# One-hots ahead of weight splits, seven split slots, and softmax sums on TensorE in a graph network kernel

### What does this kernel compute?

```python
h = jnp.maximum(_layernorm(x, axis=-1), 0.0)
feat = jnp.concatenate([n_f[edge_src], n_f[edge_dst]], axis=1)      # n_f is h
e_hh = jax.nn.relu(feat[:E_HH] @ W_hh + b_hh)                       # the same for oo and ho
logit = (e_f @ W_a + b_a)[:, 0]
m = jax.lax.stop_gradient(jax.ops.segment_max(logit, edge_dst, num_segments=N))
ex = jnp.exp(logit - m[edge_dst])
alpha = ex / den[edge_dst]                                          # den: segment sum of ex
z_f = jax.ops.segment_sum(alpha[:, None] * n_f[edge_src], edge_dst, num_segments=N)
nf2 = jnp.concatenate([n_f, z_f], axis=1)
out = x + concat([relu(nf2[:NH] @ W_hn + b_hn), relu(nf2[NH:] @ W_on + b_on)])
```

### What was edited?

POOL makes the one-hots of the first ten tiles as soon as the sorted edges are there, ahead of the low parts of HO_D and HH. From HH on, chunks use seven split slots (three taken from a buffer of the oo edges) instead of four; highs and lows of HH and FILL are placed at other tiles of the loop, and six units of W_hh instead of four go ahead of it. One low part (FILL+13) goes from POOL to DVE. In the softmax, the sum over the three edge types and the division by the total are done by fp32 matmuls that also transpose, with a diagonal of the inverse sums made by ACT; they stand ahead of the last pair of FILL chunks. ACT copies alpha after four highs of ON_Z, where it was after eight and one of HN_Z. One FILL product stands ahead of the last scatter.

```diff
+        MORE = SPLIT + 3
+        more = ([(few_slots[:, i, :], few_slots[:, i + 3, :]) for i in range(3)]
+                + [(w_hi[:, i, :], w_lo[:, i, :]) for i in range(SPLIT)])
+        late = ([more[(FILL - HH + i) % MORE] for i in range(MORE)]
+                + [(table_slots[:, i, :], table_slots[:, i + 4, :]) for i in range(4)])
...
-        HH_UNITS, HH_FIRST = 4 * KC, 4
+        HH_UNITS, HH_FIRST = 4 * KC, 6
...
-            low_parts(HO_D)
-            for n in range(HH, HH + SPLIT):
-                low_part(n)
...
-            late = {hh_at(2 * i): HH + i for i in range(SPLIT, 2 * KC)}
-            early_fill = {hh_end + 10 + 4 * i: FILL + i for i in range(6)}
-            for t in range(ST):
+            for t in range(RING):
                 hots(t)
-                if t in late:
-                    low_part(late[t])
-                if t in early_fill:
-                    low_part(early_fill[t])
-            for n in range(FILL + 6, FILL + 2 * KC):
+            low_parts(HO_D)
+            for n in range(HH, HH + 4):
                 low_part(n)
+            low_after = {RING + 1 + 2 * i: HH + 4 + i for i in range(2 * KC - 4)}
+            low_after.update({RING + 25 + 3 * i: FILL + i for i in range(MORE)})
+            for t in range(RING, ST):
+                hots(t)
+                if t in low_after:
+                    low_part(low_after[t])
+            low_part(FILL + KC - 1)
+            low_parts(FILL + KC)
...
-            for n in range(HH, HH + 2):
+            for n in range(HH, HH + 4):
                 high_part(n)
             win_high(1, 1)
+            high_part(HH + 4)
             win_high(1, 0)
-            for n in range(HH + 2, HH + SPLIT):
-                high_part(n)
...
-            free_at = {HH + i: 2 * (i - SPLIT) + 1 for i in range(SPLIT, 2 * KC)}
-            high_at = {hh_at(u) + 1: n for n, u in free_at.items() if u >= HH_FIRST}
-            fill_at = {hh_end + 8 + 3 * i: FILL + i for i in range(EARLY)}
+            high_at = {1 + 2 * i: HH + 5 + i for i in range(2 * KC - 5)}
+            high_at.update({22 + 3 * i: FILL + i for i in range(MORE)})
...
-            high_parts(ON_Z)
-            high_part(HN_Z)
+
+            def over_sum(c):
+                act.wait_ge(sum_inverse, c + 1)
+                nc.scalar.activation(over_sums[:, c, :], ident[:, :], ACT.Copy, scale=small[:, 4, c:c + 1]).then_inc(over_ready, 1)
+
+            over_sum(0)
+            high_part(ON_Z)
+            over_sum(1)
+            for c in range(1, 4):
+                high_part(ON_Z + c)
             act.wait_ge(alphaT_done, 1)
             nc.scalar.copy(alphaT.rearrange("p c n -> p (c n)"), psum[:, 4, :]).then_inc(alphaT_ready, 1)
             for k in range(4):
+                high_part(ON_Z + 4 + k)
                 act.wait_ge(z_done, k + 1)
...
+            low_part(FILL + KC + 5)
             for c in range(NT):
                 dve.wait_ge(exp_done, c + 1)
...
-                own(nc.vector.reciprocal(small[:, 4, c:c + 1], small[:, 3, c:c + 1]))
-                own(nc.vector.tensor_tensor(soft[:, 2, 0:N], weights[:, 0, :], weights[:, 1, :], ALU.add))
-                own(nc.vector.tensor_tensor(soft[:, 2, N:2 * N], soft[:, 2, 0:N], weights[:, 2, :], ALU.add))
-                nc.vector.tensor_scalar(alpha[:, c, :], soft[:, 2, N:2 * N], small[:, 4, c:c + 1], None,
-                                        ALU.mult).then_inc(alpha_ready, 1)
+                nc.vector.reciprocal(small[:, 4, c:c + 1], small[:, 3, c:c + 1]).then_inc(sum_inverse, 1)
...
+            def alpha_transposed():
...
+                pe.wait_ge(counts_ready, 2)
+                for c in range(NT):
+                    pe.wait_ge(over_ready, c + 1)
+                    for s_tile in range(NT):
+                        for m in range(NTYPE):
+                            ins = nc.tensor.matmul(psum[:, 4, s_tile * N + c * P:s_tile * N + (c + 1) * P],
+                                                   soft[:, c, m * N + s_tile * P:m * N + (s_tile + 1) * P], over_sums[:, c, :],
+                                                   start=(m == 0), stop=(m == NTYPE - 1), skip_group_check=True)
+                ins.then_inc(alphaT_done, 1)
...
+                if c == KC - 2:
+                    alpha_transposed()
```

More of the change, by code:

```diff
@@ L115, in gnn_kernel @@
         src_hot = flat[:, 2816:2816 + RING * WIN].rearrange("p (q n) -> p q n", q=RING)
-        alpha = flat[:, 1536:1536 + NT * N].rearrange("p (c n) -> p c n", c=NT)
+        absent = flat[:, 1536:1536 + NT * N].rearrange("p (c n) -> p c n", c=NT)
+        over_sums = flat[:, 2048:2048 + NT * P].rearrange("p (c n) -> p c n", c=NT)
         soft = scratch[:, 1, :].rearrange("p (i n) -> p i n", i=3)
@@ L164, in gnn_kernel @@
          hot_ready, tr_done, hotT_half, hotT_ready, gather_done, logit_ready, scaled_ready, scatter_done,
-         packed_ready, counts_ready, exp_bias, exp_done, alpha_ready, alphaT_done, alphaT_ready,
+         packed_ready, counts_ready, exp_bias, exp_done, sum_inverse, over_ready, alphaT_done, alphaT_ready,
          z_done, z_hi, z_lo, first_complete, folded, summed_up, out_ready, out_saved) = [sem(s) for s in (
@@ L174, in gnn_kernel @@
              "hot_ready tr_done hotT_half hotT_ready gather_done logit_ready scaled_ready scatter_done "
-             "packed_ready counts_ready exp_bias exp_done alpha_ready alphaT_done alphaT_ready "
+             "packed_ready counts_ready exp_bias exp_done sum_inverse over_ready alphaT_done alphaT_ready "
              "z_done z_hi z_lo first_complete folded summed_up out_ready out_saved").split()]
@@ L189, in gnn_kernel @@
         few_slots = few[:, :].rearrange("p (i d) -> p i d", i=6)
[L190 to L194, removed]
+        MORE = SPLIT + 3
[3 more added lines that the diff above has]
+                + [(table_slots[:, i, :], table_slots[:, i + 4, :]) for i in range(4)])
+        LATE = len(late)
         def row(v):
@@ L203, in slot_of @@
         def slot_of(n):
-            if n < FILL:
+            if n < HH:
                 return w_hi[:, n % SPLIT, :], w_lo[:, n % SPLIT, :]
-            return late_hi[(n - FILL) % LATE], late_lo[(n - FILL) % LATE]
+            return more[(n - HH) % MORE] if n < FILL else late[(n - FILL) % LATE]
         def by_pool(n):
@@ L210, in by_pool @@
             return c in {HO_D: (1, 3, 5, 7), HH: range(KC), HH + KC: range(KC), FILL: range(KC),
-                         FILL + KC: range(KC), ON_Z: (1, 3, 5, 7), HN_Z: (1, 3, 5)}.get(s, ())
+                         FILL + KC: (0, 1, 2, 3, 4, 6, 7), ON_Z: (1, 3, 5, 7), HN_Z: (1, 3, 5)}.get(s, ())
         def low_taken(n):
@@ L401, in high_part @@
                 act.wait_ge(w_in[n % RAW], 16 * (n // RAW + 1))
-                if SPLIT <= n < FILL + SPLIT:
+                if SPLIT <= n < HH:
                     act.wait_ge(chunk_used, n + 1 - SPLIT)
-                elif FILL + SPLIT <= n < FILL + SPLIT + 3:
-                    act.wait_ge(hh_scaled, 1)
-                elif FILL + SPLIT <= n < FILL + LATE:
+                elif HH <= n < HH + 3:
+                    act.wait_ge(few_scattered, FEW - 1)
+                elif HH <= n < FILL + MORE:
+                    act.wait_ge(chunk_used, n + 1 - MORE)
+                elif FILL <= n < FILL + LATE:
                     act.wait_ge(gather_done, ST)
@@ L555, in scaled @@
                                      scale=logit[:, q:q + 1]).then_inc(scaled_ready, 1)
-            free_at = {HH + i: 2 * (i - SPLIT) + 1 for i in range(SPLIT, 2 * KC)}
-            high_at = {hh_at(u) + 1: n for n, u in free_at.items() if u >= HH_FIRST}
-            fill_at = {hh_end + 8 + 3 * i: FILL + i for i in range(EARLY)}
+            high_at = {1 + 2 * i: HH + 5 + i for i in range(2 * KC - 5)}
+            high_at.update({22 + 3 * i: FILL + i for i in range(MORE)})
+            assert all(t > hh_at(2 * (n - MORE - HH) + 1) for t, n in high_at.items() if 2 * (n - MORE - HH) >= HH_FIRST)
             transposed(0)
-            for n, u in free_at.items():
-                if u < HH_FIRST:
-                    high_part(n)
             for t in range(ST):
@@ L571, in _ @@
                     high_part(high_at[t])
-                if t in fill_at:
-                    high_part(fill_at[t])
                 if t == hh_end + 3:
@@ L594, in _ @@
                                p_block[WIN:P, :].rearrange("p (c j n) -> p j c n", c=NT, j=2)[:, j, :, :]).then_inc(counts_ready, 1)
-            for n in range(FILL + EARLY, FILL + 2 * KC):
+            for n in range(FILL + MORE, FILL + 2 * KC):
                 high_part(n)
-                if n == FILL + LATE + 1:
+                if n == FILL + LATE + 2:
                     for c in range(NT):
@@ L610, in _ @@
                 nc.scalar.copy(z1[:, two, 0, :], z_tile(k, 1)).then_inc(z_hi, 1)
[L611 to L614, removed]
+            high_parts(HN_Z)
             def fold_out(complete, bank, rows, cols):
@@ L926, in _ @@
```

(19 more changed lines are left out.)

### Where does the old version spend its time?

The page is one execution under the profiler, slowest core; times in us unless marked ns, Lnnn a source line. Parts: engine busy times, 40 slices in busy tenths (PEclk is TensorE's granted clock), DMA queues, the critical chain, the costliest instruction groups (busy, mean ns, idle before and its releaser), DMA issues.

```text
span 382.1 us, 5164 instructions
## 1 busy us (share of the span) xinstructions
PE 329.7 (86%) x1650; PEld 270.2 (71%) x1650; DVE 262.5 (69%) x360; ACT 201.9 (53%) x374; POOL 204.1 (53%) x260
## 2 busy tenths in 40 slices
PE   0699999899999992799999999969889899309995
PEld 0578988688888772588878888757667787208883
DVE  4798599488523495076766767877978789903594
ACT  3846453422131547368758765758887745232531
POOL 3910794000021175978888883357995499820640
PEclk9999999999999997799999999978999999858999
DMA  8854215341313253313331330011123055161453
GB/s 273 295 210 181 96 62 207 118 155 69 128 63 137 82 183 121 110 57 110 112 110 57 111 109 4 0 57 55 73 94 112 23 203 214 55 220 66 169 220 96
DMA packets 15043, 46.04 MB, mean 120 GB/s; under 512 B 1638, under 2 KB 1770, under 8 KB 15018
## 3 DMA queue, kind: packets, MB, share of 16 engines
q1 hardware_dynamic: 14682, 45.16, 33.1%
q0 software_dynamic: 336, 0.55, 0.4%
HBM read 44.65 MB, written 1.05 MB: 120 GB/s over the span
## 4 chain that ended last, share of the span: by engine, by line
PE 67%; DVE 14%; ACT 8%; POOL 4%; issue 3%; DMA 3%; SPq 0%; ACTq 0%
PE psum L1002 42%; PE psum L1202 15%; PE psum L1192 4%; POOL w_lo L334 3%; ACT w_hi L410 3%; DVE psum L719 3%; PE psum L1276 2%; PE psum L1098 2%; DMA w_raw<-in_L_gnn_W_hn 2%; ACT table L456 2%; DVE scratch L947 1%; DVE scratch L953 1%; DMA pairs<-in_x 1%; DVE scratch L954 1%; DVE scratch L952 1%
## 5 line engine op out<-in xcount | busy, mean ns | idle before, releaser
L719 DVE SCALAR_TENSOR_TENSOR psum<-psum,wa_row 128x1024 f32<-128x1024 f32 (+1 forms) x82 | 99.8, 1220 | 60.2 <-PE psum L1202 41.6
L334 POOL TENSOR_TENSOR w_lo<-w_raw,w_hi 128x1024 fp32r<-128x1024 f32 x30 | 74.1, 2477 | 105.2 <-ACT w_hi L410 105.2
L1202 PE MATMUL psum<-table,hotT 128*128 x300 | 90.8, 425 | 0.4 <-DVE psum L719 0.3
L410 ACT CAST w_hi<-w_raw 128x1024 fp32r<-128x1024 f32 x60 | 62.2, 1046 | 51.5 <-PE psum L1002 41.2
L1002 PE MATMUL psum<-w_hi,nfT_hi 128*128 128x512 f32 x192 | 63.8, 400 | 0.5 <-POOL w_lo L334 0.4
L1002 PE MATMUL psum<-w_lo,nfT_hi 128*128 128x512 f32 x192 | 62.7, 394 | 0.0
L1202 PEld LDWEIGHTS psum<-table,hotT 128*128 128x128 f32 x300 | 52.8, 193 | 10.9 <-issue 1.7
L1002 PE MATMUL psum<-w_hi,nfT_lo 128*128 128x512 f32 x176 | 57.5, 393 | 0.0
L548 ACT CAST hotT<-psum 64x256 fp32r<-64x256 f32 x75 | 27.3, 364 | 34.4 <-PE psum L1192 34.3
L1192 PE MATMUL psum<-ident,scratch 128*64 128x128 f32 x150 | 29.6, 280 | 16.1 <-POOL scratch L365 12.6
L1002 PEld LDWEIGHTS psum<-w_lo,nfT_hi 128*128 128x128 f32 x192 | 36.6, 191 | 8.1
(11 more groups left out here) (199 smaller groups left out, 429.5 us busy)
## 6 DMA issues: line engine op xcount, KB each, us to landing
w_raw<-in_L_gnn_W_oo SPq DMA_DIRECT2D x16, 512.0 KB, 4.2
w_raw<-in_L_gnn_W_ho SPq DMA_DIRECT2D x16, 512.0 KB, 3.1
w_raw<-in_L_gnn_W_hh SPq DMA_DIRECT2D x16, 512.0 KB, 3.7
w_raw<-in_L_gnn_W_hn SPq DMA_DIRECT2D x16, 512.0 KB, 3.3
w_raw<-in_L_gnn_W_on SPq DMA_DIRECT2D x16, 512.0 KB, 3.2
pairs<-in_x SPq DMA_DIRECT2D x2, 512.0 KB, 4.1
w_raw<-in_x SPq DMA_DIRECT2D x2, 512.0 KB, 4.7
wa_row<-in_L_gnn_W_a POOLq DMA_DIRECT2D x1, 512.0 KB, 4.9
```

Of the source, the lines that this page charges most:

```text
L334: tt(slot_of(n)[1], w_raw[:, n % RAW, :], slot_of(n)[0].bitcast(F32), ALU.subtract).then_inc(lo_pool, 1)
L410: nc.scalar.copy(slot_of(n)[0], w_raw[:, n % RAW, :]).then_inc(hi_ready, 1)
L719: return nc.vector.scalar_tensor_tensor(out=z, in0=z, scalar=0.0, in1=w, op0=ALU.max, op1=ALU.mult, accum_out=to)
L1202: ins = nc.tensor.matmul(pz[b][:, h * BANK:(h + 1) * BANK], hotT[:, b, a, :], win_rows[:, h * BANK:][:, bass.ds(at, BANK)], start=(a == DS ...
```

### What were the times without the change?

| what | us |
|---|---|
| median of 3 executions (lowest, highest) | 384.88 (383.49, 385.25) |
| the profiled execution, its own time | 383.9 |
| span of the profiled execution | 382.1 |
| PE, DVE, POOL, ACT busy | 329.7, 262.5, 204.1, 201.9 |
| POOL low part of a weight chunk (L334), mean | 2.477 |
| POOL one-hot (L364 or L365), mean; a tile takes two | 0.444 |
| ACT high part (L410), mean | 1.046 |

### What did the forecast say?

The prediction took the kernel's middle and end as bound by PE's waits on other engines' program order: 384.9 - 12.6 (one-hots) + 3.5 (new stalls) - 14.6 (softmax end) - 3 (clock) = 358.2 us, range 350 to 367.

### What happened to the run time?

New time over old: 0.9496, so faster.

The changed kernel takes 365.36 us (median of 4 executions, 363.73 to 366.25); the kernel before, run beside it on the same chip, took 384.71 us. The ratio is 0.9496, with a 95% interval of 0.9472 to 0.9521: 5.0% or 19.4 us faster.

A forecast was written before the change was run, and what follows sets the result against it.

The forecast's parts named there:

- 14.6 us of waits gone at the softmax end: Softmax end: PE's waits of 5.6 us for alpha and 9.0 us for ACT's copy of alpha both go.
- 12.6 us of waits for one-hots gone: Edge loop: PE's waits for POOL's one-hots, 9.3 us ahead of the loop and 3.3 us inside, all go.
- 3.5 us of new stalls in the edge loop: First chunks: POOL's fifth W_hh low part stands behind scatter-gated one-hots; 3 to 4 us of stalls, then none.
- 3 us of clock: Behind the gaps that go, the lower clock (0.86 and 0.94 in the stage table) is spared: 3 us.
- 5.6 us (PE waiting for alpha): Softmax: three DVE steps per half leave the chain, PE sums instead, ready before the fill product ends; 5.6 us go.
- 9.0 us (PE waiting for ACT's copy): Softmax end: ACT's copy of alpha, queued behind nine weight highs, no longer stands behind late highs; 9.0 us go.
- 12 x 0.11 = 1.3 us: Softmax: PE's alpha sums take 12 matmuls of 0.11 us each, 1.3 us in place of 1.1.
- The feared other side: Edge loop: low parts behind scatter-gated one-hots stall PE about 2.7 us at each of twelve chunks, 388 us; slower 0.03.
- The 9.3 us wait ahead of the loop: Ahead of the edge loop: PE's first transpose waits 9.3 us for POOL's one-hots, queued behind four W_hh low parts; it goes.
- the condition that the forecast named: Last products: the forecast time holds as long as W_on and W_hn arrive in time for a PE 14 us sooner.

### Why was the prediction right, and where it was not?

The forecast was 358 us, between 350 and 367; measured were 365.36 us, near the upper end. It counted 14.6 us of waits gone at the softmax end, 12.6 us of waits for one-hots gone, 3.5 us of new stalls in the edge loop, and 3 us of clock gained.

- **The main cause of the outcome is the softmax end.** With the old sums and the old order of ACT put back, and all else as changed, the kernel took 382.04 us: 16.7 of the 19.4 us are made there. The forecast took 5.6 us (PE waiting for alpha) and 9.0 us (PE waiting for ACT's copy) as gone, and they went: PE goes from the fill product over the alpha sums to z with no wait, and z starts at 326.06 in place of 342.98 us. The 3 us of clock were forecast for all gaps together and were not measured as a whole; at z the first product took 3.45 in place of 5.25 us, at a clock of 1.00 in place of 0.74.
- **Both halves of it carry their own share.** With ACT's order alone put back the kernel took 375.09 us, 9.7 more than changed: ACT sat in front of highs whose transfers landed one after the other, and PE waited 7.1 us for the copy. With DVE's sums alone put back it took 371.51 us, 6.2 more: PE waited 4.0 us for the last DVE step. The steps are that dear while POOL splits weights beside them: in that run's trace a step took 2.51 us beside POOL and 0.42 us once POOL had stopped.
- **One size in it was off.** The alpha sums on PE were forecast at 12 x 0.11 = 1.3 us, from a row of 64 fp32 matmuls in 7.14 us. They took 2.68 us: the profile counts 24 instructions for the 12 in the code, as its 64 stand for 32, so one costs 0.22 us. 1.4 us were lost there.
- **The step that failed is the loop.** The forecast took all 12.6 us of PE's waits for one-hots as removed, "3 to 4 us of new stalls over the first chunks, then none" as the price, and so about 9 us as the gain. Without the new softmax end the change measures 2.9 us (382.04 beside 384.90), and that is most of the 7 us between forecast and measurement. In the trace the loop gains 10.8 us (5.1 ahead of its first tile, 5.7 behind tile 49) and loses 8.3 us between tiles 3 and 8. The cause of the stall was forecast rightly, down to the tile: POOL's fifth W_hh low part stands behind one-hots that wait for a scatter. Its price was not. The waits themselves are 2.8 and 1.6 us, not far from the forecast; but behind them the granted clock fell to its lower level (0.52 and 0.50 in stretches of about 3 us, 0.80 in the mean from 164 to 181 us). With that low part ahead of the waiting one-hots, and the later ones of W_hh two tiles earlier each, the clock was 1.00 there and the kernel took 357.75 us, 7.6 less. A gap of PE was priced at its length, and here it cost about twice that.
- **That this run lands on the forecast is no confirmation.** The 358 us had 3.5 us of stalls counted in, and in the run with 357.75 us the two stalls are gone. The range held because the softmax end, the larger term, came as forecast.
- **The stall ended where it was said to.** The feared other side, a stall at each of twelve chunks and 388 us, did not come: from tile 8 to tile 49 changed kernel and kernel before keep the same pace (3.2 and 3.5 us apart). By the code POOL makes a low part every two tiles there and PE uses one up every three, so POOL's lead grows; that this is the reason is argued, not measured.
- **The 9.3 us wait ahead of the loop went, but not wholly into time.** The first tile came 5.1 us earlier. 2.5 us are a new wait at the same place, for a table that DVE makes: a step of DVE ahead of it took 2.8 us while POOL split weights, and 0.75 us in the kernel before, where POOL idled just then. PE also came to this place 1.6 us later, at 147.8 us. Two more W_hh units (0.7 us each) stand ahead of the loop, moved work and no loss.
- **One part of the change was overlooked.** Two groups of the edge sort were moved behind the second chunk of the ho product; before they filled time in which PE would wait for a low part. With them put back the first tile came 2.6 us earlier and the kernel took 363.64 us, 1.7 less (the trace gives 2.7; the intervals of the times overlap).
- **The weights of the last products came in time,** the condition that the forecast named: behind z, no wait of PE for a weight is listed.

### What carries over to other kernels?

When an engine copies something small that the next stage hangs on, see what stands ahead of it in that engine's program order: here it stood behind nine early splits that waited for transfers, and moving it ahead of five of them brought 9.7 us. A queue in program order that mixes gated work (one-hots that need a free ring slot) with work that others wait for is to be checked item by item at its first turns, when the lead is not yet built up. And price a gap of PE with the lower clock that can follow it, not by its length alone: here two waits of 4.4 us together cost 8.3 us.

### What did the runs show of the hardware?

DVE is held up by POOL in operations between buffers of SBUF, and by a lot: an add of 128x256 fp32 took 2.51 us while POOL split weights and 0.42 us once POOL had stopped, a multiplication by a column 2.37 and 0.35 us, in the same run of the same kernel, the one with DVE's sums alone put back. Each of the four slow steps there (2.05 to 2.51 us) ended 0.15 to 0.28 us after a low part of POOL ended; the last of them at 327.65 us, after POOL's last end at 327.37 us. So such a step took as long as what was left of POOL's instruction (2.45 to 3.13 us there), where alone it needed 0.35 or 0.42 us. The Trainium skill, SBUF — State Buffer, section "Who interferes with whom", states that a DVE instruction with two SBUF inputs contends with a GpSimd instruction that reads SBUF. It also states that in DVE's 2-port modes whoever issues first gets the shared port pair for the whole instruction, and the other blocks. The trace agrees for the adds, which have two inputs in SBUF and ended when POOL's instructions did; in which mode the multiplication ran, no run here shows.
